# The state-space layer of a decoder kernel on Trainium2: the next half group's first feature tile begun inside the present one, and Silus, decay sums and squares in another order

## The chip, the cores and the metric

The kernel runs on one core of one Trainium2 chip. The metric is the device time of one execution in microseconds (us). Before the change three runs took 3739.14, 3747.37 and 3752.53 us; the median, 3747.37 us, is what the change is compared with.

The engines are called by their short names: PE is TensorE (matrix products and transposes by a product with the identity), ACT is ScalarE (activation functions and copies), DVE is VectorE, POOL is GpSimd, and SP is the engine whose queue issues the DMA transfers. Each engine takes its instructions in the order in which they were written, and waits for others on semaphores.

## The reference, cut to what matters

The kernel computes two decoder layers: a state-space layer, cross attention and a quantised linear layer, then self attention, cross attention and a linear layer. Only the state-space layer is touched. Its part of the reference:

```python
h = x * rsqrt(mean(x * x) + EPS) * norm_w
proj = einsum('bsd,od->bso', h, in_proj_w)
gate, hBC, dt = split(proj)
hBC = silu(causal_conv(hBC, conv_w, conv_b))
hid, B, C = split(hBC)
dt = softplus(dt + dt_bias)
M = einsum('bcihn,bcjhn->bcijh', C, B) * exp(segsum(A * dt))
y = einsum('bcijh,bcjhp->bcihp', M, hid * dt) + D * hid
yg = y * silu(gate)
yg = yg * rsqrt(mean(yg * yg over the group) + EPS)
out = residual + (yg * gnorm_w) @ out_proj_w.T
```

There are 8 sequences of 128 tokens, 512 features in the model, 128 heads of 64, and 8 groups of heads with one B and one C each.

## The kernel before, in words

`mamba_layer` works through the G = 8 groups of heads, and each group in two half groups (hf = 0 and 1) of 8 heads. All products of PE are done as three products of a high and a low part (`three_products`, L210 to L212). A half group has two stages.

**Projections.** A group has NT = 10 feature tiles of 128 input features: tile 0 is B, tile 1 is C, tiles 2 to 9 are the heads' inputs. The first half group takes tiles 0 to 5, the second 6 to 9. For each tile f, SP loads the weight rows (`load`, L1449), PE turns them (`turn_weights`, L1566) into a PSUM bank, ACT copies the high part (`take_weights`, L1757) and DVE subtracts it for the low part (`split_weights`, L1899, writing `mb_wx_lo`). PE then projects the tile for sequences 0 to 3 (half 0) and 4 to 7 (half 1) into `ps_x[half]` with 12 products each (`project`); ACT makes two copies of the result (`take_projection`, L1768 and L1769), DVE adds the three other taps of the convolution (`convolve`, L1911), ACT applies Silu (`activate`, L1782), and for the heads' tiles PE turns the result back into `ps_s` (`turn_hidden`, L1593), from where ACT copies it (`take_hidden`, L1790). Weights of the gate (kind "g") and of the output (kind "o") are turned and split between these steps. The list `order` says in which order all weights of a group come; SP's loads, and the counts that PE, ACT and DVE wait for, follow from it, and `bank_of` gives each turned weight a PSUM bank.

**Sequences.** For b = 0 to 7: PE makes the decay sums of the next sequence (`decay_sums`, L1636), ACT their Relu and Exp (`exponentials`, L1805 and L1807, into `mb_mix`), DVE scales the hidden inputs (`step_inputs`, L1927) and multiplies the decays by B C (`mixing`, L1973). PE multiplies the heads (`heads`, L1658), DVE adds the skip and multiplies by the gate (`gated`, L1985 and L1991), ACT copies the high part (`take_gated`, L1812) and squares (`square`, L1816), DVE makes the low part (`split_gated`, L1977), and PE projects it to the model's features one sequence later (`output`, L210 to L212 into `mb_ps_o`), which DVE copies or adds into `acc` (`take_output`, L2000 and L2003). The gate's products come in eight quarters q = 0 to 7 (`gates`, 24 products each into `ps_x[q % 2]`), whose Silu ACT applies (`take_gate`, L1799): quarters 0 to 2 ahead of the sequences, quarter b + 3 in sequence b. In the second half group POOL sums the squares, PE sums them over the features (`squares_of_tokens`, L1675), DVE adds epsilon (L2006, in `take_output`), POOL takes the root and DVE adds the scaled result into X (`add_output`, L2012).

Before the change a half group's first weights are turned when all its predecessor's work on PE but the last output has been issued; that last `output` follows the new half group's first projection. The order of ACT in sequence b is: Relu and Exp of b + 1, then the gate's Silus, then the copy and the squares of b. The Silus stand there as

```python
for q in ((2,), (3,), (), (4, 5), (), (6, 7), (), ())[b]:
    take_gate(u, q)
take_gated(u * B + b, b)
square(u * B + b)
```

Group 0 is written out straight, and groups 1 to 7 are one loop (`groups`), so that each engine jumps back six times. Turned weights wait for their bank: a half group's first one for `s_yadd`, the count of finished head sums.

Of the kernel before, what the change touches and what calls it, by code (L numbers as in the profile page):

```python
# [1287 lines left out]
def mamba_layer(nc, t, X, ident):  # L1288
# [30 lines left out]
    tiles = [list(range(0, 2 + FH)), list(range(2 + FH, NT))]  # L1319
    order = []  # L1320
    for part in tiles:
        order.append(("x", part[0]))
        for f in part:
            order += [("x", f + 1)] * (f + 1 in part) + [("g", f - 2), ("o", f - 2)] * (f >= 2)
# [14 lines left out]
    with stage:  # L1339
# [41 lines left out]
        turned = ps_w + [ps_o]  # L1381
# [32 lines left out]
        def groups(eng, group):  # L1414

            group(0, True)
            with eng.Fori(1, G) as g:
                group(g, False)
# [12 lines left out]
        with nc.Block() as block:  # L1431
            @block.sync
            def _(sp):
# [42 lines left out]
                def group(g, first):  # L1476
                    for hf in range(2):
                        begin = at["x", tiles[hf][0]]
                        for kind, f in order[begin:at["x", tiles[1][0]] if hf == 0 else NW]:
# [3 lines left out]
                        for b in range(B):  # L1483
                            load_sums(g, hf, b)

                groups(sp, group)
# [3 lines left out]
            def _(pool):  # L1490
# [51 lines left out]
                def group(g, first):  # L1542
                    for b in range(B):
                        sum_squares(g, 0, b)
                    for b in range(B):
                        sum_squares(g, 1, b)
                        if b >= 1:
                            root_mean_square(g, b - 1)
# [5 lines left out]
            def _(pe):  # L1554
                def turn_weights(g, kind, f):
# [28 lines left out]
                def turn_hidden(g, f, half, hf):  # L1584
                    k = 2 * (g * NT + f) + half
                    pe.wait_ge(s_act, k + 1)
                    pe.wait_ge(s_hid, 2 * (g * FT + f - 2) + max(half - 1, 0))
                    if f in (2, 2 + FH):
# [36 lines left out]
                def decay_sums(g, hf, b):  # L1625
# [4 lines left out]
                    if b == 0:  # L1630
                        pe.wait_ge(s_hid, 2 * (g * FT + (hf + 1) * FH))
# [45 lines left out]
                def half_group(g, hf, ends_last, first_of_all):  # L1677
                    u = 2 * g + hf
                    first, final = tiles[hf][0], tiles[hf][-1]
                    turn_weights(g, "x", first)  # L1680
                    for f in tiles[hf]:
                        for half in range(2):
                            if half == 0 and f < final:
                                turn_weights(g, "x", f + 1)
                            if f >= 2:
                                turn_weights(g, "go"[half], f - 2)
# [7 lines left out]
                            if f - 1 >= 2 and f > first:  # L1694
# [5 lines left out]
                    if first_of_all and hf == 0:  # L1700
                        pe.wait_ge(s_hid, 2 * FH)
                        sum_steps()
                    decay_sums(g, hf, 0)
                    gates(g, hf, 2)
                    for b in range(B):
                        if b + 1 < B:
# [9 lines left out]
                def group(g, first):  # L1716
                    half_group(g, 0, not first, first)
# [526 lines left out]
```

## Time and profile before

| | before |
|---|---|
| median of 3 runs | 3747.37 us |
| the profiled execution, its own time | 3749.85 us |
| its span, first to last instruction | 3748.1 us |
| mean granted TensorE clock | 0.945 |
| busy: PE, ACT, DVE, POOL | 89%, 52%, 65%, 20% |
| the state-space layer in it | about 50 to 1950 us |

A busy PE says little here, as products are pipelined and take longer when the granted clock is low; the waits and the clock say more. In a timeline each row gives the start, the duration, the engine, the line and the operation, with the tile written and the tiles read, how many instructions were merged, and in brackets the idle time ahead of it and what ended that. In a table of waits each row says which engine waited, at which tile and line, for which engine's tile and line, the total, the number of times and the longest. "issue" is time in which an engine stood still without waiting for anything that the profile shows.

### The profile page before, as it was taken

The page shows a single profiled execution, that of the slowest core. Times are in us where ns is not written, and L with a number is a line of the kernel's source. Part 1 is how long each engine was busy: PE and PEld are TensorE (multiplying, and loading weights), DVE is VectorE, ACT ScalarE, POOL GpSimd, SP SyncE. Part 2 cuts the span into 40 slices and gives each one's busy share as a digit, 9 for nine tenths or more (in the row PEclk, how much of TensorE's full clock was granted, in tenths as well). Part 3 has the DMA queues.
Part 4 walks back from the last instruction along what each step waited for, and adds up shares of the span by engine and source line. Part 5 has one row for each costly group of instructions (what it writes and reads, how often), then busy time and mean ns, then how long its engine had stood idle before and what let it go on. Part 6 is the DMA issues. An engine that isn't in the chain of part 4 may idle for free. (4 is left out here: it accounts for less than half of the span.)

```text
span 3748.1 us, 60028 instructions
## 1 busy us (share of the span) xinstructions
PE 3327.7 (89%) x20076; PEld 2813.2 (75%) x20076; DVE 2447.8 (65%) x4192; ACT 1963.0 (52%) x4076; POOL 740.4 (20%) x804
## 2 busy tenths in 40 slices
PE   5699989988898898998979999998489889999995
PEld 4577777777777777777767888887367678888884
DVE  5566666666566665666666777776766466666665
ACT  5465656656566565665654444443156444444441
POOL 3111120111201112011123323331211022222221
PEclk8799999999999999999999999999699789999998
DMA  2111101011010111001111100100100010110001
GB/s 70 48 37 41 38 29 29 26 42 37 29 29 26 42 37 29 29 26 43 37 49 46 45 30 29 40 29 1 52 1 0 1 59 29 36 39 29 29 12 42
DMA packets 112307, 124.08 MB, mean 33 GB/s; under 512 B 10261, under 2 KB 68010, under 8 KB 111994
## 3 DMA queue, kind: packets, MB, share of 16 engines
q1 hardware_dynamic: 111994, 120.04, 10.4%
q8 instruction: 180, 2.95, 0.3%
q14 instruction: 133, 1.09, 0.1%
HBM read 113.72 MB, written 6.29 MB: 32 GB/s over the span
## 5 line engine op out<-in xcount | busy, mean ns | idle before, releaser
L1911 DVE SCALAR_TENSOR_TENSOR mb_conv<-mb_padded,mb_conv_w,mb_conv 128x512 f32<-128x512 f32 x480 | 373.2, 778 | 174.6 <-ACT mb_conv L1769 147.8
L1526 POOL TENSOR_TENSOR mb_squares<-mb_squares 128x256 f32<-128x256 f32 x128 | 102.6, 802 | 1392.9 <-ACT mb_squares L1816 1392.9
L210 PE MATMUL mb_ps_x<-mb_h_hi,mb_wg_hi 128*128 128x256 f32 x1024 | 323.8, 316 | 49.5 <-ACT mb_gate L1799 49.5
L211 PE MATMUL mb_ps_x<-mb_h_lo,mb_wg_hi 128*128 128x256 f32 x1024 | 309.2, 302 | 0.0
L212 PE MATMUL mb_ps_x<-mb_h_hi,mb_wg_lo 128*128 128x256 f32 x1024 | 308.7, 301 | 0.0
L210 PE MATMUL mb_ps_x<-mb_h_hi,mb_wx_hi 128*128 128x512 f32 x640 | 272.0, 425 | 8.3 <-DVE mb_wx_lo L1899 8.3
L1805 ACT ACTIVATE mb_mix<-mb_ps_s 128x1024 f32<-128x1024 f32 x128 | 131.2, 1025 | 273.2 <-PE mb_ps_s L1636 272.1
L210 PEld LDWEIGHTS mb_ps_x<-mb_h_hi,mb_wg_hi 128*128 128x128 f32 x1024 | 216.7, 212 | 70.8 <-ACT mb_gate L1799 53.4
L757 ACT ACTIVATE xa_probs<-xa_masked,xa_negmax 128x128 f32<-128x128 f32 x512 | 200.3, 393 | 115.3 <-DVE xa_negmax L878 115.3
L212 PE MATMUL mb_ps_x<-mb_h_hi,mb_wx_lo 128*128 128x512 f32 x640 | 258.6, 404 | 0.0
L211 PE MATMUL mb_ps_x<-mb_h_lo,mb_wx_hi 128*128 128x512 f32 x640 | 257.4, 402 | 0.0
L750 ACT ACTIVATE xa_o_hi<-xa_ps_o 128x512 fp32r<-128x512 f32 x128 | 77.0, 602 | 330.5 <-PE xa_ps_o L212 330.5
L210 PE MATMUL mb_ps_o<-mb_wo_hi,mb_yT_hi 128*128 128x512 f32 x512 | 209.4, 409 | 24.9 <-DVE mb_acc L2003 13.0
L1973 DVE TENSOR_TENSOR mb_mix<-mb_mix,mb_cb 128x1024 f32<-128x1024 f32 x128 | 156.2, 1220 | 102.4 <-ACT mb_mix L1807 101.8
L211 PEld LDWEIGHTS mb_ps_x<-mb_h_lo,mb_wg_hi 128*128 128x128 f32 x1024 | 217.1, 212 | 0.0
L212 PEld LDWEIGHTS mb_ps_x<-mb_h_hi,mb_wg_lo 128*128 128x128 f32 x1024 | 216.0, 211 | 0.0
L210 PE MATMUL xa_ps_y<-xa_wo_hi,xa_o_hi 128*128 128x512 f32 x512 | 213.5, 417 | 2.8 <-DVE xa_o_lo L882 2.8
L210 PE MATMUL xa_ps_qkv<-xa_wq_hi,xa_q_hi 128*128 128x512 f32 x512 | 204.2, 399 | 11.7 <-DVE xa_v_lo L840 7.9
L1768 ACT ACTIVATE mb_padded<-mb_ps_x 128x512 f32<-128x512 f32 x160 | 96.0, 600 | 208.0 <-PE mb_ps_x L212 207.9
L212 PE MATMUL xa_ps_qkv<-xa_wq_hi,xa_q_lo 128*128 128x512 f32 x512 | 204.7, 400 | 0.0
L211 PE MATMUL mb_ps_o<-mb_wo_lo,mb_yT_hi 128*128 128x512 f32 x512 | 204.6, 400 | 0.0
L212 PE MATMUL mb_ps_o<-mb_wo_hi,mb_yT_lo 128*128 128x512 f32 x512 | 204.1, 399 | 0.0
(368 smaller groups left out, 9502.5 us busy)
## 6 DMA issues: line engine op xcount, KB each, us to landing
mb_raw_x<-L_attn_in_proj_w SPq DMA_DIRECT2D x80, 256.0 KB, 3.2
mb_raw_g<-L_attn_in_proj_w SPq DMA_DIRECT2D x64, 256.0 KB, 2.8
mb_raw_o<-L_attn_out_proj_w SPq DMA_DIRECT2D x64, 256.0 KB, 3.6
xa_raw_a<-L_xattn_wq SPq DMA_DIRECT2D x8, 1024.0 KB
xa_raw_a<-L_xattn_wo SPq DMA_DIRECT2D x8, 1024.0 KB, 5.1
xa_raw_a<-L_xattn_Wq SPq DMA_DIRECT2D x8, 1024.0 KB
xa_raw_a<-L_xattn_Wo SPq DMA_DIRECT2D x8, 1024.0 KB, 5.4
mb_segment<-mb_sum_rows SPq DMA_DIRECT2D x256, 8.0 KB
```

Source lines behind the costliest of these rows:

```text
L210: nc.tensor.matmul(dst, a_hi, b_hi, start=first, stop=False)
L211: nc.tensor.matmul(dst, a_hi, b_lo, start=False, stop=False)
L212: return nc.tensor.matmul(dst, a_lo, b_hi, start=False, stop=last)
L750: nc.scalar.activation(o_hi[:], ps_o[:], ACT.Copy).then_inc(s_ohi, 1)
L757: nc.scalar.activation(probs[:, g, :], masked[:, g, :], ACT.Exp, bias=negmax[:, g:g + 1], accum_out=total[:, g:g + 1]).then_inc(s_exp, 1)
L1526: nc.gpsimd.tensor_tensor(squares[:, 0:2, :], squares[:, 0:2, :], squares[:, 2:4, :], ALU.add).then_inc(s_pair, 1)
L1768: nc.scalar.activation(padded[:, part, KC - 1:], bank, ACT.Copy)
L1805: nc.scalar.activation(mix[b % 2][:], ps_s[:], ACT.Relu, scale=-1.0).then_inc(s_neg, 1)
L1911: nc.vector.scalar_tensor_tensor(out=conv[:, part, :], in0=padded[:, part, j:j + P], scalar=taps[j], in1=conv[:, part, :], op0=ALU.mult, o ...
L1973: nc.vector.tensor_tensor(mix[b % 2][:], mix[b % 2][:], over(cb[:, b, :], 1, HB), ALU.mult).then_inc(s_mix, 1)
```

## The change: what it does

1. `order` is written from a table, `ahead`: a half group's first two x weights come first, and every other weight has a slot (tile, half). The first weight of a half group is turned into `ps_x[1]`, which is free when all gate quarters have been taken.
2. In sequences 5 to 7 the next half group is begun: b = 5 turns, copies and splits the first tile's weights, b = 6 and 7 project its two halves, b = 7 turns and splits the second tile's weights. On DVE the convolution of the first tile's half 0 and the split of the second tile stand at the end of b = 7, behind `take_output(b - 1)`. The half group's own loop then begins at its second tile, and the predecessor's last `output` follows the second tile's first projection. SP loads these two weights between the segment loads of b = 3 and b = 4.
3. Ahead of the sequences the first gate products and the first decay sums come before the last hidden transposes. `exponentials` is split in two, and the first Relu (`take_decay_sums`) stands ahead of the last tile's Silu. The first half group of all keeps the old order there.
4. In the sequences ACT does the copy and the squares first, and then the gate's Silus in pairs: 2 and 3 at the end of b = 0, 4 and 5 of b = 2, 6 and 7 of b = 4.
5. The token squares on PE and the step that adds epsilon on DVE (now `take_squares`, no longer part of `take_output`) run two sequences behind instead of one, `add_output` three instead of two, and POOL's root two.
6. The last group is written out straight as well, so that the loop has six passes and five jumps.

The core of the diff:

```diff
-            bank_of.append(i % 2 if i < 4 else (i - 4) % 3)
+            bank_of.append(3 if i == 0 else (i - 1) % 2 if i < 6 else (i - 4) % 3)
-        turned = ps_w + [ps_o]
+        turned = ps_w + [ps_o, ps_x[1]]
+    ahead = [{(1, 0): ["x2"], (1, 1): [], (2, 0): ["x3"], (2, 1): ["g0"], (3, 0): ["x4", "o0"], (3, 1): ["g1"],
+              (4, 0): ["x5", "o1"], (4, 1): ["g2"], (5, 0): ["o2", "g3"], (5, 1): ["o3"]},
+             {(7, 0): ["g4", "x8"], (7, 1): ["o4", "g5"], (8, 0): ["x9", "o5"], (8, 1): ["g6"], (9, 0): ["o6", "g7"],
+              (9, 1): ["o7"]}]
+            group(0, True, False)
+            with eng.Fori(1, G - 1) as g:
+                group(g, False, False)
+            group(G - 1, False, True)
...
+        def following(g, hf):
+            return (g + 1, 0, *tiles[0][:2]) if hf else (g, 1, *tiles[1][:2])
...
                         for b in range(B):
                             load_sums(g, hf, b)
+                            if b == 3 and not (last and hf):
+                                g1, _, f0, f1 = following(g, hf)
+                                load(g1, "x", f0)
+                                load(g1, "x", f1)
...
+                    elif bank_of[n] == 3:
+                        pe.wait_ge(s_gate, half * B)
+                    elif bank_of[n] == 0 and not (isinstance(half, int) and half == 0):
+                        pe.wait_ge(s_yadd, half * B - 1)
...
                             project(g, f, half, hf)
-                            if f == first and half == 0 and ends_last:
+                            if f == second and half == 0 and not first_of_all:
                                 output(u * B - 1, B - 1)
                                 if hf == 0:
+                                    squares_of_tokens(g - 1, B - 2)
                                     squares_of_tokens(g - 1, B - 1)
...
-                    turn_hidden(g, final, 0, hf)
                     gates(g, hf, 0)
-                    turn_hidden(g, final, 1, hf)
-                    gates(g, hf, 1)
...
+                        decay_sums(g, hf, 0)
+                        gates(g, hf, 1)
+                        turn_hidden(g, final, 0, hf, behind_sums=True)
+                        turn_hidden(g, final, 1, hf)
                     gates(g, hf, 2)
...
                         heads(g, hf, b)
+                        if hf == 1 and b >= 2:
+                            squares_of_tokens(g, b - 2)
                         if b + 3 < B:
                             gates(g, hf, b + 3)
+                        if b == 5 and not last_of_all:
+                            turn_weights(g1, "x", f0)
+                        if b == 6 and not last_of_all:
+                            project(g1, f0, 0, hf1)
+                        if b == 7 and not last_of_all:
+                            project(g1, f0, 1, hf1)
+                            turn_weights(g1, "x", f1)
                         if b >= 1:
                             output(u * B + b - 1, b - 1)
-                            if hf == 1:
-                                squares_of_tokens(g, b - 1)
...
+                    if not first_of_all:
+                        take_decay_sums(u * B, 0)
                     activate(g, final, 1, hf)
...
                         if b + 1 < B:
+                            take_decay_sums(u * B + b + 1, b + 1)
                             exponentials(u * B + b + 1, b + 1)
-                        for q in ((2,), (3,), (), (4, 5), (), (6, 7), (), ())[b]:
-                            take_gate(u, q)
                         take_gated(u * B + b, b)
                         square(u * B + b)
+                        if b in (0, 2, 4):
+                            take_gate(u, b + 2)
+                            take_gate(u, b + 3)
+                        if b == 5 and not last_of_all:
+                            take_weights(g1, "x", f0)
+                        if b == 6 and not last_of_all:
+                            take_projection(g1, f0, 0)
+                        if b == 7 and not last_of_all:
+                            take_projection(g1, f0, 1)
+                            take_weights(g1, "x", f1)
...
+                def take_squares(g, b):
+                    dve.wait_ge(s_sum, g * B + b + 1)
+                    dve.wait_ge(s_added, g * B)
+                    nc.vector.tensor_tensor(rms[:, b:b + 1], ps_t[:, 0, b:b + 1], eps[:], ALU.add).then_inc(s_msq, 1)
...
+                        if f == second and not first_of_all:
                             take_output(g - 1 if hf == 0 else g, 1 - hf, B - 1)
                             if hf == 0:
-                                add_output(g - 1, B - 2)
+                                take_squares(g - 1, B - 2)
+                                take_squares(g - 1, B - 1)
...
                         split_gated(u * B + b, b)
                         if b >= 1:
                             take_output(g, hf, b - 1)
-                        if b >= 2 and hf == 1:
-                            add_output(g, b - 2)
+                        if hf == 1 and b >= 2:
+                            take_squares(g, b - 2)
+                        if hf == 1 and b >= 3:
+                            add_output(g, b - 3)
+                        if b == 5 and not last_of_all:
+                            split_weights(g1, "x", f0)
+                        if b == 7 and not last_of_all:
+                            convolve(g1, f0, 0)
+                            split_weights(g1, "x", f1)
```

## Rows read from the trace of the kernel before

**Rows 1.** Waits of PE in the state-space layer, 50 to 1950 us

```profile
PE mb_ps_x L210 <- ACT mb_gate L1799: 49.5, 16, 3.1
PE mb_ps_w L1658 <- DVE mb_mix L1973: 34.2, 42, 1.3
PE mb_ps_s L1593 <- ACT mb_hid L1790: 31.2, 16, 2.2
PE mb_ps_w L1566 <- issue: 23.0, 12, 2.8
...
PE mb_ps_w L1566 <- DVE mb_wx_lo L1899: 15.4, 17, 3.1
PE mb_ps_o L210 <- DVE mb_acc L2003: 13.0, 17, 1.5
PE mb_ps_o L210 <- DVE mb_acc L2000: 11.8, 16, 0.7
PE mb_ps_x L210 <- DVE mb_wx_lo L1899: 8.3, 8, 1.9
```

**Rows 2.** Timeline of PE, sequences of two half groups

```profile
1092.20 0.38 PE L210 MATMUL mb_ps_x<-mb_h_hi,mb_wg_hi 128*128 128x256 f32 x1
...
1098.02 0.73 PE L1636 MATMUL mb_ps_s<-mb_segment 10*128 10x512 f32 x4
...
1102.88 0.58 PE L210 MATMUL mb_ps_x<-mb_h_hi,mb_wg_hi 128*128 128x256 f32 x1 [3.10 <-ACT mb_gate L1799]
...
1111.37 0.73 PE L1636 MATMUL mb_ps_s<-mb_segment 10*128 10x512 f32 x4
...
1207.80 0.58 PE L210 MATMUL mb_ps_x<-mb_h_hi,mb_wg_hi 128*128 128x256 f32 x1 [3.10 <-ACT mb_gate L1799]
...
1215.28 0.73 PE L1636 MATMUL mb_ps_s<-mb_segment 10*128 10x512 f32 x4
```

**Rows 3.** Windows: length, then PE, PEld, DVE, ACT, POOL busy; PEclk, DMA share, GB/s

```profile
1014.50:1019.70 5.20, 5.18 (x12) 4.11 (x13) 0.63 (x1) 0.00 (x0) 0.00 (x0) 0.50 0.59 182
1064.30:1066.20 1.90, 0.07 (x1) 0.00 (x0) 1.59 (x4) 1.90 (x4) 0.00 (x0) 1.00 0.00 0
...
1102.80:1108.10 5.30, 5.22 (x24) 5.22 (x25) 1.30 (x2) 1.55 (x4) 1.19 (x2) 0.50 0.00 0
```

**Rows 4.** Timeline of ACT while PE waits for the gate

```profile
1098.80 1.03 ACT L1805 ACTIVATE mb_mix<-mb_ps_s 128x1024 f32<-128x1024 f32 x1 [3.07 <-PE mb_ps_s L1636]
1099.86 1.06 ACT L1807 ACTIVATE mb_mix<-mb_mix 128x1024 f32<-128x1024 f32 x1
1100.93 1.28 ACT L1799 ACT_TABLE_LOAD   x1
1102.23 1.09 ACT L1799 ACTIVATE mb_gate<-mb_ps_x 128x512 f32<-128x512 f32 x2
```

**Rows 5.** Timeline of PE between the stages; then the costliest groups, DVE's mixing

```profile
1066.29 0.66 PE L1593 MATMUL mb_ps_s<-ident_sb,mb_xT 128*128 128x128 f32 x4 [1.93 <-ACT mb_hid L1790]
...
1078.69 1.09 PE L1658 MATMUL mb_ps_w<-mb_mix,mb_hid 128*64 128x128 f32 x16 [1.27 <-DVE mb_mix L1973]
...
L1973 DVE TENSOR_TENSOR mb_mix<-mb_mix,mb_cb 128x1024 f32<-128x1024 f32 x128 | 156.2, 1220 | 102.4 <-ACT mb_mix L1807 101.8
```

**Rows 6.** Timeline of DVE at the boundary of two groups

```profile
1008.31 0.74 DVE L2012 SCALAR_TENSOR_TENSOR X<-mb_acc,mb_rms,X 128x512 f32<-128x512 f32 x1
1013.59 0.69 DVE L1899 TENSOR_TENSOR mb_wx_lo<-mb_ps_w,mb_wx_hi 128x512 fp32r<-128x512 f32 x1 [4.54 <-ACT mb_wx_hi L1757]
...
1021.43 2.54 DVE L1911 SCALAR_TENSOR_TENSOR mb_conv<-mb_padded,mb_conv_w,mb_conv 128x512 f32<-128x512 f32 x3 [6.29 <-ACT mb_conv L1769]
1023.89 0.68 DVE L2003 TENSOR_TENSOR mb_acc<-mb_acc,mb_ps_o 128x512 f32<-128x512 f32 x1
```

**Rows 7.** Timeline of PE at the same boundary, behind the loop's jump

```profile
1009.17 0.54 PE L1566 MATMUL mb_ps_w<-ident_sb,mb_raw_x 128*128 128x128 f32 x3 [2.17 <-issue]
1012.47 1.23 PE L1566 MATMUL mb_ps_w<-ident_sb,mb_raw_x 128*128 128x128 f32 x5 [2.76 <-issue]
```

**Rows 8.** DMA issues by tile: KB each, median us from issue to landing

```profile
mb_raw_x<-L_attn_in_proj_w SPq DMA_DIRECT2D x80, 256.0 KB, 3.2
```

More of the change, by code:

```diff
@@ L1319, in mamba_layer @@
     tiles = [list(range(0, 2 + FH)), list(range(2 + FH, NT))]
+    ahead = [{(1, 0): ["x2"], (1, 1): [], (2, 0): ["x3"], (2, 1): ["g0"], (3, 0): ["x4", "o0"], (3, 1): ["g1"],
+              (4, 0): ["x5", "o1"], (4, 1): ["g2"], (5, 0): ["o2", "g3"], (5, 1): ["o3"]},
+             {(7, 0): ["g4", "x8"], (7, 1): ["o4", "g5"], (8, 0): ["x9", "o5"], (8, 1): ["g6"], (9, 0): ["o6", "g7"],
+              (9, 1): ["o7"]}]
+    ahead = [{slot: [(name[0], int(name[1:])) for name in names] for slot, names in part.items()} for part in ahead]
     order = []
[L1321 to L1324, printed above, removed]
+    for part, slots in zip(tiles, ahead):
+        order += [("x", part[0]), ("x", part[1])]
+        for names in slots.values():
+            order += names
     at = {key: n for n, key in enumerate(order)}
@@ L1474, in load_sums, with group @@
                                      cols_of[b, :, :, heads].rearrange("part low h t -> low part h t")).then_inc(s_segment[b % 2], 16)
-                def group(g, first):
+                def group(g, first, last):
                     for hf in range(2):
                         begin = at["x", tiles[hf][0]]
-                        for kind, f in order[begin:at["x", tiles[1][0]] if hf == 0 else NW]:
+                        for kind, f in order[begin + 2:at["x", tiles[1][0]] if hf == 0 else NW]:
                             load(g, kind, f)
@@ L1540, in root_mean_square, with group @@
                     nc.gpsimd.tensor_tensor(rms[:, b:b + 1], rms[:, b:b + 1], power[:], ALU.pow).then_inc(s_rms, 1)
-                def group(g, first):
+                def group(g, first, last):
                     for b in range(B):
@@ L1675, in squares_of_tokens, with half_group @@
                     nc.tensor.matmul(ps_t[:, 0, b:b + 1], sq_sum[:, b, :], ones, start=True, stop=True).then_inc(s_sum, 1)
[L1677 removed]
+                def half_group(g, hf, first_of_all, last_of_all):
                     u = 2 * g + hf
[L1679 to L1681 removed]
+                    first, second, final = tiles[hf][0], tiles[hf][1], tiles[hf][-1]
+                    for f in tiles[hf][1:]:
                         for half in range(2):
[L1683 to L1686, printed above, removed]
+                            for kind, n in ahead[hf][f, half]:
+                                turn_weights(g, kind, n)
                             project(g, f, half, hf)
[L1688 removed]
+                            if f == second and half == 0 and not first_of_all:
                                 output(u * B - 1, B - 1)
                                 if hf == 0:
+                                    squares_of_tokens(g - 1, B - 2)
                                     squares_of_tokens(g - 1, B - 1)
@@ L1823, in half_group @@
                         for half in range(2):
-                            if first_of_all and hf == 0 and (f, half) in step_parts:
+                            if first_of_all and (f, half) in step_parts:
                                 step_parts[f, half]()
-                            if half == 0 and f < final:
-                                take_weights(g, "x", f + 1)
-                            if f >= 2:
-                                take_weights(g, "go"[half], f - 2)
+                            for kind, n in ahead[hf][f, half]:
+                                take_weights(g, kind, n)
@@ L1857, in begin_steps, with group @@
+                def group(g, first, last):
+                    half_group(g, 0, first, False)
+                    half_group(g, 1, False, last)
                 def begin_steps():
@@ L2058, in half_group, with group @@
                             take_output(g, hf, b - 1)
-                        if b >= 2 and hf == 1:
-                            add_output(g, b - 2)
-                def group(g, first):
-                    half_group(g, 0, not first, first)
-                    half_group(g, 1, True, first)
+                        if hf == 1 and b >= 2:
[7 more added lines that the diff above has]
+                            split_weights(g1, "x", f1)
+                def group(g, first, last):
+                    half_group(g, 0, first, False)
+                    half_group(g, 1, False, last)
                 dve.wait_ge(s_dwhi, 1)
```

123 lines of the change are left out of this document (71 added, 52 removed).

## The prediction, as made before the result

> **What bounds the kernel now.** I read the waits of TensorE (PE) first, over the state-space layer alone. The rows name eight things that stop PE in every half group, 186 us in all [rows 1]. Except for the stall called "issue" each of them is another engine handing something over late, so the order of the instructions is the limit there, not an engine at its peak. The largest is the gate's Silu: 49.5 us in 16 waits, one of 3.1 us in each half group. I then followed PE in time order around it. Where nothing waits, the two projections of a gate quarter and the output projection behind them take 5.82 us (1092.20 to 1098.02); behind the 3.10 us gap the same work takes 8.49 us in one half group and 7.48 us in another [rows 2]. The windows say why: in the stretch behind the gap the granted clock is 0.50, the lower of the two levels (1.2 of 2.4 GHz), while a gap of 1.9 us left it at 1.00 [rows 3]. So a long gap is paid twice: 3.1 us of idling and 2.67 or 1.66 us of slow products behind it, of which I take 2.1. Last, ScalarE (ACT) in the same microseconds: it waits for the decay sums, does Relu, Exp, a table load, and only then the Silu that PE is waiting for [rows 4]. The Silu's input had been ready long before; it stands too late in ACT's order.
>
> **The sum's base.** The waits of [rows 1] are 186 us. To them come the slow products: 16 x 2.1 = 34 us behind the gate gap, and some 2 us at each of the six jumps of the group loop, where the twelve products of one half tile take 5.20 us at 0.50 [rows 3] against about 2.9 at the full clock: 12 us. Together 232 us of 3748 can be won by order alone. The edits leave the number of products, copies and bytes as it is; I count what of the 232 us stays or comes back. Sequences of a half group are b = 0 to 7, T is the moment when PE ends output(6).
>
> **Gate Silus moved (after b = 0, 2 and 4, in pairs).** Silu 4, on which PE waited, now runs at the end of b = 2, ahead of the Relu of b = 3, while PE is in output(1) and the next decay sums. PE reaches the gate products of b = 3 about 5 us after it. This wait goes, 16 x (3.1 + 2.1) = 83 us. Next in line is Silu 2, which stood ahead of the copy and squares of b = 0 and now stands behind them and behind a table load of 1.28 us [rows 4]: the head products (1.09, [rows 5]), their gating on DVE, copy, squares, table load and the Silu make some 6.1 us from the start of b = 0, against 5.9 us of PE work until the gate products of b = 1 ask for it. So it is about 0.3 us late, and the mixing of sequence 1 another 0.2. Bounds: 0, as Silu 2 could be just in time, and 3.1 us, the wait it replaces; I take 0.5 in all, 8 us.
>
> **Gate products and first decay sums ahead of the last hidden transposes.** PE waits 1.93 us for the hidden copy and later 1.27 us for the first mixing [rows 5]. In the new order the gate products fill the first wait. Relu, two Silus and the two hidden copies fit beside the second and third gate products. Behind the last hidden transposes ACT still has two copies (1.0), a table load (1.28) and the Exp (1.06, [rows 4]), then VectorE (DVE) the mixing (1.2, [rows 5]), some 4.8 us with the hand-overs, while PE has gate products (2.9) and decay sums (0.75). A wait of 1.15 us stays: 16 x 1.15 = 18 us. Bounds: 0 and today's 3.2.
>
> **First tile begun in b = 5 to 7.** PE's waits there for the mixing and for the accumulator's copy go, as two half-tile projections of 2.9 us lie between. The first one (b = 6) needs the split of the transposed weights, which DVE does last in b = 5: behind the copy of output(4), 0.6 us late in the first half of a group. In the second half DVE also has the addition into X (0.74, [rows 6]) ahead of it, 1.4 us late. Mean 1.0 at 15 boundaries, 15 us; bounds 0 and 1.9, the largest such wait seen [rows 1].
>
> **The boundary itself.** Here I expect a new stall. In b = 7 DVE's order is: copy output(6) when PE has ended it (0.68, [rows 6]), in a second half group also the square's mean and the addition (0.8), the convolution of the new first tile (three instructions, 2.46 from 1021.43 to 1023.89), and last the split of the second tile's weights (0.69). PE behind output(6) has only transposes (0.4 to 0.9) before the second tile's projection, which needs that split. With 0.25 us of hand-over the split ends at T + 4.0, or T + 4.8 in a second half. PE idles 3.5 us at 8 boundaries and 4.3 at 7: 58 us. Bounds: 0, if DVE were done in time, and 5.5, today's two jump stalls with the transposes between them [rows 7]. These gaps are longer than the 3.10 us behind which the clock fell, so I add 2.0 us of slow products to each, 30 us; bounds 0 and 2.67.
>
> Between groups a second one follows. The squares of token 7 on PE need the mean of token 6, which DVE now takes behind the convolution of the second tile's first half and the copy of output(7). The second tile's first projection ends at T + 10.1 (T + 4.9 and 5.2 at the low clock); behind ACT's copies of it (1.5) the convolution (2.46) and the copy (0.6) put the mean at T + 14.8, while PE has ended output(7) at T + 13: 1.8 us, 2.0 with DVE's own delays, x 7 = 14 us. Bounds 0 and 4.6 (full clock, DVE still in its jump). Behind PE at that point queue the second half-tile projection and all of the group's tiles.
>
> **The jump.** PE stands still for 2.17 and 2.76 us after the jump of the loop with nothing to wait for [rows 7]; six jumps become five, and each now lies inside the wait for DVE's split, so I count nothing more for it, and at most 3.8 (23.0/6, [rows 1]) if the two add up. The Trainium skill (Runtime: NRT & Kernel Launch, section "Instruction fetch mechanics") says that a taken branch whose target is not in the fetch window stalls its engine until the target page is fetched. The trace agrees for PE; for DVE it shows only that it idled 4.54 us there, waiting for ACT [rows 6]. By the page DVE would stall too, now between the split and the first tile's second convolution; the wait for token 6's mean would be some 0.3 us longer at five jumps, 1.5 us in all.
>
> **The rest.** SP issues the loads of the next two tiles between the segment loads of b = 3 and 4 instead of after b = 7: two of 256 KB that land in 3.2 us [rows 8], 20 us ahead of their use; the segment loads queued behind them are wanted some 15 us later. POOL's roots run one sequence later, and DVE's additions into X with them; the other sums cover both. The first half group keeps its old hidden order (2 us), the last its old tail (3 us). A third copy of the group's code: nothing, as the 12 issue waits of [rows 1] are two at each of six jumps, and none stands where the first, straight copy runs into the loop.
>
> **Sum.** What stays: 8 + 18 + 15 + 58 + 30 + 14 + 5 = 148. 232 - 148 = 84 us. The profiled execution took 3749.85 us (span 3748.1 and 1.75 around it): 3749.85 - 84 = 3665.9. The median of the runs shown, 3747.37, is 2.5 lower, so I say 3664.
>
> **The rivals.**
> - **The clock holds at the boundary.** The transposes in the gap might keep it at full. For: 2.17 us idle, three transposes and part of 2.76 us passed before 0.50 shows [rows 7]. Against: 3.10 us was enough [rows 2]. 30 us more: 3634. Chance 0.14.
> - **The boundary costs nothing**, because DVE gets its convolution in while PE projects. 102 us of stalls go, the jumps' 29 us come back: 3591. Against: DVE takes its instructions in order, and output(6) stands first. Chance 0.06.
> - **The gate wait only moves**, to Silu 2 behind the copy, squares and table load of b = 0. If ACT is 3 us later there than I add up, the 83 us are lost again: about 3747, and the change does not do what it says. Against: that chain has one wait, and it is short. Chance 0.08.
> - **Slower: the clock stays low past the boundary.** Place: PE's first two tiles, as the gap at the split is followed by the one at the squares. Every us at 0.50 loses half a us; the gain is gone when each of 15 boundaries loses 5.6 us more, 11 us of low clock beyond the 4 counted. With 20 us it is 3664 + 150 = 3814. For: two gaps in 13 us. Against: the low stretches of [rows 3] are 5.2 and 5.3 us long. Chance 0.06.
>
> **How the numbers follow.** The forecast has the remaining 0.66; its own range, from the bounds at the boundary (about +-1.5 to 3 us at 15 places), is 3640 to 3712. The range asked for takes in the first rival: 3628 to 3712. Left out are 0.06 + 0.08 + 0.06. A measurement of this kernel can tell 0.3%, 11 us, from no change. Faster: 0.66 + 0.14 + 0.06 = 0.86; same: 0.08; slower: 0.06.
>
> **What would show it.** Right: no PE wait on the gate's Silu of about 3 us; that on the hidden copy gone; waits for the mixing near 1.2 us once per half group; a wait of 3 to 5 us for the weight split at every boundary, granted clock 0.50 behind it; about 2 us at seven token squares, released by the mean on DVE. Wrong: no boundary wait (second rival), a wait of some 3 us for the gate in b = 1 (third), or a low clock through the first two tiles (fourth).

## The result, and the profile after

The changed kernel's median of 4 runs is 3661.09 us (3660.45 to 3663.78); the kernel before, beside it on the same chip, has 3746.83 us (3739.14 to 3752.53). The ratio is 0.9774, with a 95% interval of 0.9756 to 0.9792. The forecast was 3664. The profiled execution after takes 3661.21 us, its span is 3659.3 us, and the mean granted clock is 0.956 instead of 0.945.

The waits of PE over the state-space layer, 50 to 1870 us of the kernel after (us in total, times, longest), answer to [rows 1]:

```profile
PE mb_ps_x L210 <- DVE mb_wx_lo L1960: 45.0, 23, 4.2
PE mb_ps_w L1588 <- DVE mb_wx_lo L1960: 36.0, 15, 3.4
PE mb_ps_w L1682 <- DVE mb_mix L2034: 19.2, 28, 1.1
PE mb_ps_t L1699 <- DVE mb_rms L2070: 17.8, 17, 2.0
...
PE mb_ps_t L1628 <- DVE mb_cb L1979: 5.4, 1, 5.4
...
PE mb_ps_x L210 <- ACT mb_gate L1841: 4.2, 16, 0.3
...
PE mb_ps_w L1588 <- issue: 1.4, 3, 0.5
```

The gate's wait has gone from 49.5 to 4.2 us and that for the hidden copy is off the list. The row for `mb_cb` is a single wait in the first half group. In their place the two largest rows are now waits for DVE's split of the turned weights, 81 us together. Where they stand is seen in PE's timeline at one boundary of two groups, and, in the last row, at a boundary inside a group:

```profile
962.27 0.47 PE L210 MATMUL mb_ps_x<-mb_h_hi,mb_wx_hi 128*128 128x512 f32 x1 [1.15 <-DVE mb_wx_lo L1960]
...
976.06 0.65 PE L1588 MATMUL mb_ps_w<-ident_sb,mb_raw_x 128*128 128x128 f32 x4 [0.41 <-issue]
...
980.40 0.49 PE L210 MATMUL mb_ps_x<-mb_h_hi,mb_wx_hi 128*128 128x512 f32 x1 [3.68 <-DVE mb_wx_lo L1960]
...
989.89 0.38 PE L1699 MATMUL mb_ps_t<-mb_through,mb_sq_sum 128*128 128x1 f32 x2 [1.98 <-DVE mb_rms L2070]
...
1008.55 0.66 PE L1588 MATMUL mb_ps_w<-ident_sb,mb_raw_g 128*128 128x128 f32 x4 [1.40 <-DVE mb_wx_lo L1960]
...
1099.77 0.66 PE L1588 MATMUL mb_ps_w<-ident_sb,mb_raw_x 128*128 128x128 f32 x4 [3.41 <-DVE mb_wx_lo L1960]
```

Five idle times, in order: the first tile's split (b = 6), the jump, the second tile's split at the boundary, the squares of token 7, and a wait for the split of tile 4 under the turn of the gate's weights, which the prediction does not have. DVE's timeline at the same boundary shows why the second tile's split is late:

```profile
975.78 0.69 DVE L2064 TENSOR_TENSOR mb_acc<-mb_acc,mb_ps_o 128x512 f32<-128x512 f32 x1 [2.97 <-PE mb_ps_o L212]
976.39 0.15 DVE L2070 TENSOR_TENSOR mb_rms<-mb_ps_t,mb_eps 128x1 f32<-128x1 f32 x1
976.46 0.74 DVE L2076 SCALAR_TENSOR_TENSOR X<-mb_acc,mb_rms,X 128x512 f32<-128x512 f32 x1
977.11 2.54 DVE L1972 SCALAR_TENSOR_TENSOR mb_conv<-mb_padded,mb_conv_w,mb_conv 128x512 f32<-128x512 f32 x3
979.57 0.68 DVE L1960 TENSOR_TENSOR mb_wx_lo<-mb_ps_w,mb_wx_hi 128x512 fp32r<-128x512 f32 x1
983.57 2.54 DVE L1972 SCALAR_TENSOR_TENSOR mb_conv<-mb_padded,mb_conv_w,mb_conv 128x512 f32<-128x512 f32 x3 [3.32 <-issue]
```

DVE first idles 2.97 us for output(6) and only then, in its written order, does the copy, the mean, the addition, the convolution and the split. Neither of the last two needs output(6).

The windows of the kernel after (length; PE, PEld, DVE, ACT, POOL busy; PEclk; DMA) give the layer as a whole and three stretches behind such idle times:

```profile
50.00:1860.00 1810.00, 1651.74 (x10729) 1362.23 (x10727) 1250.17 (x1996) 1111.97 (x1595) 318.48 (x395) 0.97 0.12 36
980.40:985.50 5.10, 5.10 (x15) 4.05 (x16) 1.64 (x3) 2.15 (x4) 0.00 (x0) 0.67 0.22 77
989.90:995.00 5.10, 5.10 (x19) 4.13 (x19) 0.16 (x1) 0.56 (x2) 1.10 (x2) 0.67 0.00 0
1100.18:1104.61 4.43, 4.43 (x15) 3.48 (x14) 2.90 (x5) 1.92 (x4) 0.00 (x0) 0.61 0.00 0
```

The same view of the kernel before has, beside the layer, two stretches of the same work behind the wait for the hidden copy of [rows 5]:

```profile
50.00:1944.00 1894.00, 1680.74 (x10733) 1404.36 (x10731) 1229.40 (x1995) 1157.08 (x1627) 295.51 (x394) 0.95 0.12 34
...
832.10:835.60 3.50, 3.47 (x17) 3.47 (x18) 1.29 (x2) 1.12 (x2) 0.00 (x0) 0.53 0.02 5
...
1066.30:1070.00 3.70, 3.70 (x32) 3.70 (x33) 1.26 (x2) 1.27 (x3) 0.00 (x0) 1.00 0.00 0
```

In the layer rows PE's idle time falls from 1894.0 - 1680.7 = 213.3 us to 1810.0 - 1651.7 = 158.3 us, by 55 us; its busy time for the same products falls by 29 us, which is the clock. Together 84. The last two rows are the finding on the clock: behind the same wait of 1.93 us PE ran at 0.53 in one half group and at 1.00 in another, with 17 products in 3.5 us against 32 in 3.7.

To weigh the clock, the table takes PE's busy time times (1 - granted clock) in windows of half a us over the layer, and puts each slow stretch down to the longest idle time at its start or just ahead of it:

| busy time lost to the low clock, us | before | after |
|---|---|---|
| behind the gate's wait | 34.9 (16 of 16) | 0 |
| behind the loop's jump | 15.7 (6 of 6) | 0 |
| behind the wait for the hidden copy | 13.7 (8 of 16) | 0 |
| behind the wait for the mixing | 8.5 (5 times) | 0 |
| behind the boundary's wait for the split | 0 | 28.0 (15 of 15) |
| behind the squares of token 7 | 0 | 10.2 (6 of 7) |
| the layer's start | 7.6 | 8.8 |
| sum | 80.4 | 47.0 |

### The profile page after: what moved, and what is told of

The parts are those of the page before. It is cut to its first block and busy times, and to the rows that moved or that the text cites. A ratio compares the mean times of both kernels' runs of the same rounds, so it can differ in the third digit from the quotient of the medians.

```text
span 3659.3 us, 59512 instructions
## 1 busy us (share of the span) xinstructions
PE 3294.4 (90%) x20076; PEld 2768.1 (76%) x20076; DVE 2468.8 (67%) x4192; ACT 1915.9 (52%) x4044; POOL 762.5 (21%) x804
## 5 line engine op out<-in xcount | busy, mean ns | idle before, releaser
L1543 POOL TENSOR_TENSOR mb_squares<-mb_squares 128x256 f32<-128x256 f32 x128 | 115.3, 901 | 1286.9 <-ACT mb_squares L1860 1286.9
L210 PE MATMUL mb_ps_x<-mb_h_hi,mb_wx_hi 128*128 128x512 f32 x640 | 281.2, 439 | 46.1 <-DVE mb_wx_lo L1960 45.0
L210 PE MATMUL mb_ps_x<-mb_h_hi,mb_wg_hi 128*128 128x256 f32 x1024 | 300.1, 293 | 4.2 <-ACT mb_gate L1841 4.2
L212 PE MATMUL mb_ps_x<-mb_h_hi,mb_wg_lo 128*128 128x256 f32 x1024 | 287.7, 281 | 0.0
L211 PE MATMUL mb_ps_x<-mb_h_lo,mb_wg_hi 128*128 128x256 f32 x1024 | 287.6, 281 | 0.0
L212 PE MATMUL mb_ps_x<-mb_h_hi,mb_wx_lo 128*128 128x512 f32 x640 | 267.5, 418 | 0.0
L210 PEld LDWEIGHTS mb_ps_x<-mb_h_hi,mb_wg_hi 128*128 128x128 f32 x1024 | 193.7, 189 | 21.0 <-issue 13.0
L211 PE MATMUL xa_ps_y<-xa_wo_lo,xa_o_hi 128*128 128x512 f32 x512 | 203.2, 397 | 0.0
L212 PE MATMUL xa_ps_y<-xa_wo_hi,xa_o_lo 128*128 128x512 f32 x512 | 203.2, 397 | 0.0
L211 PE MATMUL xa_ps_qkv<-xa_wq_lo,xa_q_hi 128*128 128x512 f32 x512 | 202.9, 396 | 0.0
```

The lines of the kernel that those rows point to most:

```text
L210: nc.tensor.matmul(dst, a_hi, b_hi, start=first, stop=False)
L211: nc.tensor.matmul(dst, a_hi, b_lo, start=False, stop=False)
L212: return nc.tensor.matmul(dst, a_lo, b_hi, start=False, stop=last)
L1543: nc.gpsimd.tensor_tensor(squares[:, 0:2, :], squares[:, 0:2, :], squares[:, 2:4, :], ALU.add).then_inc(s_pair, 1)
```

## The experiments

All were timed in three rounds beside the kernel before. Its medians there are 3743.8 us for runs 1 to 4, 3740.7 for 5 to 7 and 3754.1 for 8.

| kernel | median, us | ratio to before, 95% interval |
|---|---|---|
| Silu order alone, on the kernel before | 3666.0 | 0.9787 (0.9757 to 0.9817) |
| Silu and hidden order, on the kernel before | 3613.4 | 0.9649 (0.9619 to 0.9678) |
| the change without its Silu order | 3800.2 | 1.0143 (1.0112 to 1.0173) |
| the change, split ahead of copy | 3603.6 | 0.9624 (0.9594 to 0.9653) |
| the same, squares of token 7 later | 3569.5 | 0.9539 (0.9516 to 0.9563) |
| the same, VectorE's order | 3545.3 | 0.9473 (0.9450 to 0.9497) |
| the same, with a wait ahead of the jump | 3565.2 | 0.9509 (0.9476 to 0.9542) |
| both orders, no wait between output(6) and the jump | 3620.4 | 0.9674 (0.9650 to 0.9698) |

**1. The gate's Silu order alone**, on the kernel before:

```diff
                             exponentials(u * B + b + 1, b + 1)
-                        for q in ((2,), (3,), (), (4, 5), (), (6, 7), (), ())[b]:
-                            take_gate(u, q)
                         take_gated(u * B + b, b)
                         square(u * B + b)
+                        if b in (0, 2, 4):
+                            take_gate(u, b + 2)
+                            take_gate(u, b + 3)
```

> The kernel before with one part of the change: ACT does the copy and the squares of a sequence first and the gate's Silus in pairs at the end of b = 0, 2 and 4. Theory (this part earns most of the gain): PE's wait of 49.5 us for the gate and some 30 us of slow products behind it go, about 8 us come back at Silu 2; some 3672 us, a wait on the gate of about 0.3 us in each half group. Rival (the first tile begun early earns the gain): within 10 us of the kernel before, about 3740.

Measured: 3666.0 us, profiled 3666.99, 82.9 less than the profiled execution before. Two parts of the table above do it alone: the gate's wait (49.5 less 3.1) and the slow products behind it (34.9) make 81. The other waits stand as they were, as the rows of PE's waits in this kernel show:

```profile
PE mb_ps_w L1658 <- DVE mb_mix L1974: 33.7, 41, 1.3
PE mb_ps_s L1593 <- ACT mb_hid L1790: 31.0, 16, 2.0
PE mb_ps_w L1566 <- issue: 23.7, 12, 2.6
```

So this one move earns nearly what the whole change earns (3666.0 against 3661.1 us). The rest of the change must come to about nothing in sum.

**2. The Silu order undone**, the edit of 1 reversed in the changed kernel.

> The changed kernel with the gate's Silus back in their old order, all else kept. Theory: the 3.1 us wait for the gate returns in all 16 half groups with its slow products, 75 to 80 us; about 3737 us, perhaps 10 to 20 more, as the first weights of the next half group are turned into a bank that now comes free later. Rival (the first tile begun early earns the gain): near 3670.

Measured: 3800.2 us, which is 139 more than the change and 56 more than the kernel before; the expectation, 3737 us and perhaps 10 to 20 more, was some 50 us too low. PE's waits name the part that it priced too low:

```profile
PE mb_ps_x L1588 <- ACT mb_gate L1841: 51.8, 15, 3.7
PE mb_ps_x L210 <- ACT mb_gate L1841: 44.2, 15, 3.1
```

The second row is the old wait. The first is another one: the change turns the next half group's first weights into `ps_x[1]`, which has to be empty of the last gate quarter, and with the old order ACT empties it late. The early tile therefore depends on the Silu order; without it the gate is waited for twice in each half group. The clock is the other part: the time lost to the low level, taken as in the table above, is 108 us here against 47 in the changed kernel.

**3. Silu and hidden order, without the early tile.** On the kernel before, edit 1, PE's gate products and first decay sums ahead of the last hidden transposes, and the matching order on ACT:

```diff
-                    turn_hidden(g, final, 0, hf)
                     gates(g, hf, 0)
-                    turn_hidden(g, final, 1, hf)
-                    gates(g, hf, 1)
...
+                        decay_sums(g, hf, 0)
+                        gates(g, hf, 1)
+                        turn_hidden(g, final, 0, hf, behind_sums=True)
+                        turn_hidden(g, final, 1, hf)
                     gates(g, hf, 2)
```

> The kernel before with the gate's Silu order and with the gate products and first decay sums ahead of the last hidden transposes, but without the first tile begun early, with the old order of the squares and with the loop of seven passes. Theory (the early tile as placed costs more than it saves): it saves some 94 us of waits and clock at the boundary and in b = 5 to 7, and brings back some 136 us (waits for the weight split 81, squares 18, slow products 37); without it 3620 to 3640 us, faster than the changed kernel. Rival (the early tile earns part of the gain): slower than the changed kernel, 3680 or more.

Measured: 3613.4 us, 53 less than with the Silu order alone and somewhat below the expected 3620 to 3640. Two rows of PE's waits:

```profile
PE mb_ps_w L1660 <- DVE mb_mix L1993: 32.0, 45, 1.2
PE mb_ps_w L1566 <- issue: 19.5, 11, 2.9
```

The wait for the hidden copy (31.0) is gone from the list, the time lost to the low clock, taken as above, falls from 44.9 to 24.6 us, and the stalls at the jumps, still six as in the kernel before, fall from 23.7 to 19.5. These three make the 55.5 us between the two profiled executions. This run is 48 us faster than the change. It lacks the early tile, the later squares and the last group written out straight, so that these parts together, **the early tile above all, cost 48 us as the change placed them**, 22 of them by the clock (47.0 against 24.6), the others as waits. No run has the early tile without the other two.

**4. The split ahead of the copy.** In the changed kernel, DVE's order in b = 7:

```diff
                         split_gated(u * B + b, b)
+                        if b == 7 and not last_of_all:
+                            convolve(g1, f0, 0)
+                            split_weights(g1, "x", f1)
                         if b >= 1:
                             take_output(g, hf, b - 1)
...
-                        if b == 7 and not last_of_all:
-                            convolve(g1, f0, 0)
-                            split_weights(g1, "x", f1)
```

> The changed kernel with one move on DVE in b = 7: the convolution of the next first tile and the split of the second tile's weights stand ahead of the copy of output(6) instead of behind it. Theory (the boundary's stall is DVE's order): at the 8 boundaries inside a group the 3.4 us wait and 1.6 us of slow products go, at the 2 straight group boundaries about 5.4 us, at the 5 with a jump little, as PE's jump stall of about 3.8 us comes to light; about 3610 us, 3595 to 3625. Rival (something else is late next, such as the copy of output(6) for output(7), or ACT's copy of the second tile's weights): 3650 to 3661, the wait only under another name.

Measured: 3603.6 us, 57 less than the change. PE's waits:

```profile
PE mb_ps_t L1699 <- DVE mb_rms L2070: 24.2, 17, 3.3
...
PE mb_ps_x L210 <- DVE mb_wx_lo L1960: 19.0, 20, 1.2
...
PE mb_ps_w L1588 <- DVE mb_wx_lo L1960: 10.7, 15, 1.4
```

The 3.3 to 4.2 us at 15 boundaries are gone from the two split rows (81.0 to 29.7 us), and the time lost to the clock falls from 47.0 to 32.1 us. The wait for the squares is what is late next, and PE's timeline at the same boundary has it at 2.98 us:

```profile
956.02 0.58 PE L1699 MATMUL mb_ps_t<-mb_through,mb_sq_sum 128*128 128x1 f32 x2 [2.98 <-DVE mb_rms L2070]
```

The stall of 3.8 us per jump, which I had expected to come out from under the split's wait on PE, did not: "issue" is down to one stall of 0.56 us.

**5. The squares of token 7 behind the second tile's second projection**, on PE, on top of 4:

```diff
                                 if hf == 0:
                                     squares_of_tokens(g - 1, B - 2)
-                                    squares_of_tokens(g - 1, B - 1)
+                            if f == second and half == 1 and hf == 0 and not first_of_all:
+                                squares_of_tokens(g - 1, B - 1)
```

> The kernel with the second tile's convolution and split ahead of the copy of output(6), and on TensorE the squares of the group's last eight tokens, squares_of_tokens(7), moved from behind the last half group's turn to behind the second tile's second projection. Theory (TensorE stands idle 3.0 us there because VectorE now comes late to the sums of squares, and its clock is low behind the gap): the wait and the slow products behind it go at 7 group boundaries, 7 x (3.0 + 2) = 35 us: about 3570 us (3563 to 3582). Rival (VectorE is behind by that much at the boundary, so the wait only moves to the next tiles or to the new place of the squares): 3595 us or more.

Measured: 3569.5 us, 34 less than run 4, at the forecast. The row of PE's waits for the mean falls from 24.2 to

```profile
PE mb_ps_t L1699 <- DVE mb_rms L2071: 6.6, 14, 0.8
```

The waits give 17.6 us; the rest is the clock (32.1 us lost in run 4, 17.0 here).

**6. VectorE's order for the first tile and the additions**, on top of 5: in b = 5 `split_weights(g1, "x", f0)` stands ahead of `take_output(g, hf, b - 1)`, and the three additions of the predecessor's output come two feature tiles later:

```diff
-                        if hf == 0 and f == 2 and not first_of_all:
+                        if hf == 0 and f == 4 and not first_of_all:
```

> The same, and on VectorE the first tile's split too ahead of the copy of the output before it (output(4)), and the three additions of the previous half group's output moved from feature tile 2 to feature tile 4. Theory (the waits of 1.17 us for the first tile's split at 15 half groups and of 1.4 us for the split under the group's second turn at 7 groups are the order of VectorE's work, not its load): 15 x 1.17 + 7 x 1.4 = 27 us less than the run without these two edits: about 3545 us (3535 to 3560). Rival (the copies, now later, hold up the next output's bank on TensorE, 15 x 1 us or more): no gain, within 8 us of the run without them.

Measured: 3545.3 us, 24 less than run 5 and at the forecast. The two split rows are

```profile
PE mb_ps_x L210 <- DVE mb_wx_lo L1961: 6.3, 13, 1.0
...
PE mb_ps_w L1588 <- DVE mb_wx_lo L1961: 1.6, 7, 0.3
```

against 18.8 and 10.8 us in run 5. With the clock (17.0 us lost before, 10.7 now), and less 4.2 us by which the wait for the mean grew (6.6 to 10.8), that is the gain. This is the fastest kernel of the study: 116 us under the change, 195 under the kernel before. With the orders of DVE and PE mended, the early tile and what came with it are worth their trouble: 3613 without them (run 3), 3545 with them.

**7. No wait between output(6) and the jump**, on the kernel of run 3, which has no early tile:

```diff
+                        if b == B - 1 and hf == 1:
+                            squares_of_tokens(g, b - 1)
                         if b >= 1:
                             output(u * B + b - 1, b - 1)
-                            if hf == 1:
+                            if hf == 1 and b < B - 1:
                                 squares_of_tokens(g, b - 1)
```

> The kernel with the gate tiles' order and the hidden state's order of the change but without its early first tile (3613 us), and in the second half group TensorE's squares_of_tokens(6) moved from behind output(6) to ahead of it, so that no wait stands between output(6) and the loop's jump. Theory (the jump's stall on TensorE is hidden when its sequencer can run ahead through the jump while products already issued still run): the idle time without a cause, 19.5 us now, falls to 2 or 3 us, and with the slower clock behind it some 25 us go: about 3590 us (3584 to 3600). Rival (the jump costs TensorE the same wherever the wait stands, and it is the early tile's own work that covers it in the changed kernel): 3613 us, within 6, and the idle time without a cause stays near 19 us.

Measured: 3620.4 us; the gain did not come, and "issue" fell only to 11.4 us in 9 stalls, which neither the theory (2 or 3 us) nor the rival (19 us) had. PE's timeline at two jumps shows that the edit had put a wait just ahead of output(6):

```profile
510.05 0.58 PE L1677 MATMUL mb_ps_t<-mb_through,mb_sq_sum 128*128 128x1 f32 x2 [0.97 <-POOL mb_sq_sum L1535]
...
517.53 0.76 PE L1566 MATMUL mb_ps_w<-ident_sb,mb_raw_x 128*128 128x128 f32 x5 [0.99 <-issue]
...
726.73 0.38 PE L1677 MATMUL mb_ps_t<-mb_through,mb_sq_sum 128*128 128x1 f32 x2 [0.97 <-POOL mb_sq_sum L1535]
...
730.73 0.54 PE L1566 MATMUL mb_ps_w<-ident_sb,mb_raw_x 128*128 128x128 f32 x3 [0.70 <-issue]
...
733.54 0.75 PE L1566 MATMUL mb_ps_w<-ident_sb,mb_raw_x 128*128 128x128 f32 x5 [2.27 <-issue]
```

From the last wait to the transposes behind the last stall it is 7.5 us here and 6.8 there; in run 3, counted from the accumulator's wait ahead of output(6), it is 6.9 to 7.4 at the six jumps. At the first of the two the products in between were slow and filled all but 0.99 us; at the second they were fast and 2.97 us stayed open. By these rows the stall could be a fixed delay, counted from PE's last wait, that the work in between may fill. What the stalls lost here (8 us) went to the new wait (7.7 us in all) and to the clock (32.3 us lost against 24.6). The expectation's condition "no wait stands between" was too weak; how long before the jump the last wait was seemed to be what counts, which run 8 tries.

**8. A wait put ahead of the jump**, in the kernel of run 6:

```diff
                             project(g1, f0, 1, hf1)
                             turn_weights(g1, "x", f1)
+                            if hf == 1:
+                                pe.wait_ge(s_quad, (2 * g + 2) * B)
```

> The kernel of 3545 us (early tile, VectorE's order and the squares' place mended) with one added wait: at the end of each group TensorE waits, ahead of output(6) and so some 3 us of its own work ahead of the loop's jump, for the squares of the group's last sequence. In that kernel's trace they are there 2.6 us after TensorE would begin output(6). Theory (TensorE's sequencer runs ahead of its products, so that the jump's stall is hidden when nothing has stopped it for long ahead of the jump, and shows when a wait has; in the kernels without the early tile the first products go on 7.0 to 7.5 us after the last such wait, whatever lies between): the idle time without a cause, 0.4 us now, comes back at the five jumps, 2 to 4 us each, 10 to 20 us, and at none of the two boundaries that have no jump; with 7 waits of 2.6 us and about 12 us of slow clock behind them some 45 us more: about 3590 us (3577 to 3602). Rival (it is hidden for another reason, as the place of the code or the transposes that now stand at the jump): only the seven waits and the slow clock, the idle time without a cause at most 2 us: about 3573 us (3560 to 3577).

Measured: 3565.2 us, 20 more than run 6 where the theory had 45 and the rival 28. The time lies in the rival's range; the stalls without a cause, 4.2 us, lie between the rival's 2 at most and the theory's 10 to 20. PE's timeline at two of the five jumps:

```profile
510.90 0.51 PE L210 MATMUL mb_ps_o<-mb_wo_hi,mb_yT_hi 128*128 128x512 f32 x1 [2.37 <-POOL mb_sq_sum L1552]
...
928.49 0.50 PE L210 MATMUL mb_ps_o<-mb_wo_hi,mb_yT_hi 128*128 128x512 f32 x1 [2.36 <-POOL mb_sq_sum L1552]
...
932.73 0.65 PE L1588 MATMUL mb_ps_w<-ident_sb,mb_raw_x 128*128 128x128 f32 x4 [1.16 <-issue]
```

and the two rows of PE's waits:

```profile
PE mb_ps_o L210 <- POOL mb_sq_sum L1552: 16.5, 7, 2.4
...
PE mb_ps_w L1588 <- issue: 4.2, 4, 1.4
```

The added waits are 16.5 us and the stalls 3.8 more than in run 6 (0.4), which is the whole 20. The jump's stall came back at four of the five jumps with 0.8 to 1.4 us, and at neither of the boundaries without a jump. The fifth, 510.90, is the one behind which the clock was low, so that output(6) took longer and filled the stall. So the direction is shown: in the same code, PE's jump stall comes back when a wait stops PE shortly ahead of the jump. The size is not explained: 0.8 to 1.4 us here against 3.3 to 3.7 at five of six jumps in run 3, and a delay of 4.2 us behind the wait (928.49 to 932.73) against 7. What of the rest belongs to the code at the jump's target was not tried. My forecast of the clock missed too: six of the seven waits of 2.3 to 2.4 us left it at 1.00.

## Why the total was right, and where it was not

The total came out 3 us from the forecast, and part of this is luck: the idle time fell by 13 us less than the sum has it (55 against 68), and the clock gave back 13 to 17 us more. The sum also hid that one part of the change loses time.

- **The gate's Silus** (83 us, less 8): right. 49.5 us of waiting became 4.2, the slow products behind it were 34.9 us (34 in the sum), and run 1 has the term by itself at 81 to 83. The row of 4.2 us and run 1, with 3.1, also exclude the rival by which this wait only moves.
- **The order at the hidden transposes** (18 us left): right, 19.2 for the mixing, 16 of them in 15 waits of 0.91 to 1.10 us. Run 3, without the early tile, has 15 such waits too, of 0.92 to 1.10.
- **The first tile's split** (15): its 15 idle times, 0.89 to 1.18 us each, sum to 17. The mean was right partly by chance. The working has 0.6 us in a first half and 1.4 in a second; apart from the first and last groups both have 1.15 to 1.18, and in a second half some 0.34 us more stand just ahead, as a wait for the mean at the squares of token 4.
- **The boundary** (58 idle, 30 slow): right. 8 waits of 3.3 to 3.4 and 7 of 3.6 to 4.2 us make 54, the clock 28.0. Run 4 confirms the cause, DVE's order: the split's inputs had been there.
- **The squares of token 7** (14): 7 waits of 1.57 to 2.05 us, 13.1. The step behind it failed: I counted no slow clock there, and 10.2 us were lost behind six of the seven. That is the rival of the clock that stays low, in small, and by a second fall, not by one long low stretch. (The mean's own terms, 10.1 + 1.5 + 2.46 + 0.6, give T + 14.7 and not 14.8.)
- **The sum's base** (232 us) was the larger miss. I read one wait of 1.93 us for the hidden copy, at 1064.30 in [rows 3], as one that left the clock at 1.00, and took this for all sixteen. That row covers the wait itself. Behind it the clock was at 1.00 too (the row of 1066.30 above), but eight of the sixteen were followed by the low clock, as were five waits for the mixing: 22.2 us that could be won and were not in the base. The jumps had 15.7 where I put 12. In all the clock gave back 33 us net (29 by the layer's busy time) where the sum has 34 + 12 - 30 = 16. Nor does each row of [rows 1] stand in every half group, as the prediction says: the stall belongs to six jumps and the last row has 8 waits; the 186 us are right.
- **What the sum hid.** Of its 84 us, the orders at the gate and at the hidden transposes are 83 + 31 - 8 = 106. All the rest, the early tile above all, thus comes out at a loss of 22 us by the sum's own terms, which the prediction does not say. Run 3 has both sizes: those two orders alone earn 130 us, and the rest costs 48.
- **What was not foreseen in the waits**: tile 4's split under the turn of the group's second gate weights, six times 1.4 us and once 0.7. DVE's three additions, 2.07 us together, stand ahead of that split; run 6, which moves them, has no such wait. With this, the pieces of 0.3 us at the squares of token 4 and the tail of the last group, 55 us of idle time went where the sum has 186 - 118 = 68.
- **The jump**, "nothing more": right for the sum, for another reason than the one given. It is not that the stall lies under the wait for the split; in run 4 that wait is gone, and of the stall one of 0.56 us is left. Run 8 puts it down, in part, to PE not being stopped ahead of the jump. DVE's own stall, which the trace before could not show, is the 3.32 us at 983.57; it is 2.3 to 3.4 us at the five jumps and not there at the two group boundaries without a jump. The Trainium skill (Runtime: NRT & Kernel Launch, section "Instruction fetch mechanics") has a taken branch out of the fetch window stall its engine; for DVE the trace now agrees. The 0.3 us per jump that the prediction drew from it for the squares of token 7 can't be told apart: 1.87 to 2.05 us at the jumps, 1.88 and 1.57 at the two boundaries without.
- **SP's earlier loads**, counted at nothing: no wait of PE for these transfers is in the rows after.

## What to carry to other kernels

Work pulled forward on one engine has to be placed by hand on every engine that hands it on: here PE was ready, and DVE did the one thing that PE needed last in its order, behind a copy that waited for PE itself. Ask of each in-order engine which of its instructions the other one needs next, and put that ahead of everything that waits. And count the low clock behind all idle times of one kind, not behind the first that is looked at. Where a change has several parts, sum each part by itself: a total can hide one that loses.

## What the runs showed of the hardware

A given idle time does not settle the clock. Of sixteen waits of 1.9 to 2.2 us for the hidden copy, eight were followed by the low level; five of 1.06 to 1.27 us were, too; six of seven of 2.3 to 2.4 us in run 8 were not; all of 3.1 us and more at the gate and at the boundaries were. What else decides is open.

A jump's stall on PE is not a fixed price of the loop: it was 3.2 to 4.9 us in the kernel before, where a wait stood just ahead of the last products, 0.8 to 1.4 us in run 8, and 0.4 to 0.5 us at three of five jumps, else none, in the changed kernel. With the wait for the split behind it gone as well (run 4), 0.56 us at one jump was left.
